# Rounding the gated layer's values and decayed scores into two parts for the value products

## The diff under test

The decayed scores (three tiles of 128x512 in a step) and the values (128x256) are each split. ScalarE copies the scores into an fp32r tile, GpSimd subtracts it from the scores; GpSimd does both for the values. The value products are then three fp32r matmuls for each of the three float32 ones. GpSimd's mask is issued later in the step, and ScalarE's decay exponentials come behind the norm's logarithm and square root. Three waits of TensorE are made finer: the first two gate heads wait for one of the norm's two banks, the first two score products don't wait for the copies of the values, and the third does. In the softmax layers the moments of batch elements 1 and 2 are taken at the end of the layer ahead, the square roots three slots earlier, and a weight load and a residual part move by a slot. At the end of the gated layer the normalised rows go to another tile.

```diff
-    t["gb"] = {"l1a": (32, 32, 0)}
+    t["gb"] = {"l1a": (32, 32, -32)}
...
-WEIGHT_SLOTS = {20: 0, 32: 1, 49: 2, 66: 3}
+WEIGHT_SLOTS = {22: 0, 32: 1, 49: 2, 66: 3}
...
-        12: [("m", b, 2)] + [("r", b - 1, 0)] * c["full"],
-        13: [("r", b - 1, k) for k in range(2) if k == int(c["full"]) or (k and b == BATCH)],
+        12: [("m", b, 2), ("r", b - 1, 0)],
+        13: [("r", b - 1, 1)] * (c["full"] or b == BATCH),
...
+            def low_parts(g, b):
+
+                E.to(L, g * BATCH + b)
+                E.need("py", 0)
+                E.need("rk", 2)
+                v = lvs[:, b, :] if g % 2 else lv
+                E.link(pool.tensor_copy(lvh, v))
+                E.sig(pool.tensor_tensor(v_low(g, b), v, f32(lvh), ALU.subtract), "vs")
+                for j in range(3):
+                    E.need("mh", j + 1)
+                    at = slice(j * 512, (j + 1) * 512)
+                    E.sig(pool.tensor_tensor(lMl[:, at], lM[:, at], f32(lMh[:, at]), ALU.subtract), "ml")
...
                 for b in range(BATCH):
                     step = g * BATCH + b
-                    main(b)
                     if b == 0:
                         weights(g - 1, step - 1, "pg", 1, 7)
...
                     if step:
                         lows(step - 1)
+                    main(b)
...
                     if step:
                         rests(step - 1)
+                    low_parts(g, b)
...
                         E.sig(act.activation(lsg, lsg, ACT.Ln, bias=1.0), "gl")
+
+                        for j in range(3):
+                            E.need("mm", j + 1)
+                            E.sig(act.activation(lMh[:, j * 512:(j + 1) * 512], lM[:, j * 512:(j + 1) * 512], ACT.Copy), "mh")
                         E.need("gl", 1)
                         E.sig(act.activation(lsg, lsg, ACT.Exp, scale=-1.0), "ge1")
...
                     for b in range(BATCH):
-                        decay(b)
                         if b or not first_group:
                             norm(g * BATCH + (b - 1))
+                        decay(b)
                         if b or not first_group:
                             his(g * BATCH + (b - 1))
                         gate(b)
...
+                if LAYERS[l + 1] in SOFTMAX:
+                    gather(l + 1, 1)
+                    gather(l + 1, 2)
                 E.to(l, BATCH - 1)
                 add_res(BATCH - 1, (4, 5), scl[:, 3:4])
...
-                gathers = {-4: 1, -3: 2, -2: 3, 45: 0}
+                gathers = {-5: 3, 45: 0}
...
-                    if -1 <= slot < 3 or 46 <= slot < 50:
-                        roots(3 if slot < 3 else 1, (slot + 1) % 47 % 4)
+                    if -4 <= slot < 0 or 46 <= slot < 50:
+                        roots(3 if slot < 0 else 1, (slot + 4) % 50)
...
-                        ins = rope(lk, PS[:, 2:3, 0:SEQ], 1)
+                        E.sig(rope(lk, PS[:, 2:3, 0:SEQ], 1), "rk", 1 if g % 2 == 0 else 2)
                         if g % 2 == 0:
-                            E.link(ins)
                             both = PS[:, 5, :].rearrange("p (t a d) -> p a t d", t=TT, a=2)
                             dve.tensor_copy(lv.rearrange("p (t d) -> p t d", t=TT), both[:, 0])
-                            ins = dve.tensor_copy(lvs[:, b, :].rearrange("p (t d) -> p t d", t=TT), both[:, 1])
-                        E.sig(ins, "rk")
+                            E.sig(dve.tensor_copy(lvs[:, b, :].rearrange("p (t d) -> p t d", t=TT), both[:, 1]), "rk")
...
+                        E.need("lnb", -1)
+                        wide(3, wg1, b, range(2))
+                        E.to(l, g * BATCH + b)
                         E.need("lnb", 0)
-                        E.sig(wide(3, wg1, b), "pg")
+                        E.sig(wide(3, wg1, b, range(2, GH)), "pg")
...
                         for j, (bank, kt, qt) in enumerate(((0, 0, 0), (1, 1, 1), (5, 0, 1))):
+                            if j == 2:
+                                E.need("rk", 2)
                             E.sig(pe.matmul(PS[:, bank, :].rearrange("p (h i) -> p h i", h=GH), lk[:, kt * P:(kt + 1) * P],
                                             q4[:, :, qt * P:(qt + 1) * P], start=True, stop=True), "ps")
...
-                        v = lvs[:, b, :] if g % 2 else lv
-                        pe.matmul(PS[:, 7, :], v[:, P:2 * P], lM[:, 512:1024], start=True, stop=False)
-                        E.sig(pe.matmul(PS[:, 7, :], v[:, 0:P], lM[:, 1024:1536], start=False, stop=True), "py")
+                        E.need("vs", 1)
+                        E.need("mh", 3)
+                        m = lambda part, j: part[:, j * 512:(j + 1) * 512]
+                        pairs = ((lMh, lvh), (lMh, v_low(g, b)), (lMl, lvh))
+                        for n, (part, vp) in enumerate(pairs):
+                            for kt, j in ((1, 1), (0, 2)):
+                                if n == 2:
+                                    E.need("ml", j + 1)
+                                ins = pe.matmul(PS[:, 7, :], vp[:, kt * P:(kt + 1) * P], m(part, j), start=(n == 0 and kt == 1),
+                                                stop=(n == 2 and kt == 0))
+                        E.sig(ins, "py")
                         E.need("res", 0)
-                        E.sig(pe.matmul(PS[:, 6, :], v[:, 0:P], lM[:, 0:512], start=True, stop=True), "py")
+                        E.sig(product(PS[:, 6, :], [(vp[:, 0:P], m(part, 0)) for part, vp in pairs]), "py")
```

More of the change, by code:

```diff
@@ L88, in _incs @@
     t["td"] = {s: (0, 2 * SOFTMAX[s]["turns"], 0) for s in soft}
-    for n, k in (("pq", 1), ("pk", 1), ("pg", 1), ("rq", 1), ("rk", 1), ("dex", 2), ("dsel", 1), ("ps", 3), ("mm", 3),
+    for n, k in (("pq", 1), ("pk", 1), ("pg", 1), ("rq", 1), ("rk", 2), ("dex", 2), ("dsel", 1), ("ps", 3), ("mm", 3), ("mh", 3), ("ml", 3), ("vs", 1),
                  ("py", 2), ("ge", 2), ("gl", 1), ("ge1", 1), ("gt", 2), ("sq", 2), ("sqh", 2), ("ql", 2), ("pss", 2), ("lnb", 2), ("rs", 2), ("zz", 2), ("ff", 2),
@@ L334, in build @@
         with nc.sbuf_tensor("sq_low_room", [P, 4608], F32):
-            with nc.sbuf_tensor("sq_low", [P, 1024], F32R) as sq_low_t:
-                sql = sq_low_t[:, :]
+            with nc.sbuf_tensor("m_low", [P, 1536], F32R) as m_low_t:
+                lMl = m_low_t[:, :]
+                sql = lMl[:, 0:1024]
+        with nc.sbuf_tensor("m_high_room", [P, 3072], F32):
+            with nc.sbuf_tensor("m_high", [P, 1536], F32R) as m_high_t:
+                lMh = m_high_t[:, :]
+        with nc.sbuf_tensor("v_low_room", [P, 8448], F32):
+            with nc.sbuf_tensor("v_low", [P, 256], F32R) as v_low_t:
+                lvl = v_low_t[:, :]
+        with nc.sbuf_tensor("v_high_room", [P, 10192], F32):
+            with nc.sbuf_tensor("v_high", [P, 256], F32R) as v_high_t:
+                lvh = v_high_t[:, :]
         with nc.sbuf_tensor("sq_high_room", [P, 7168], F32):
@@ L446, in build, with v_low @@
         wv1 = pair(wC, 4096, KT, 2 * P)
+        def v_low(g, b):
+            return wA[:, 4096 + b * 256:4096 + (b + 1) * 256] if g % 2 else lvl
         wg1 = pair(wC, 6144, KT, DIM)
@@ L899, in main @@
                     E.need("gb", 0)
-                    E.need("mm", 0)
+                    E.need("py", 0)
                     E.sig(pool.affine_select(out=ldd, in_=lgb, compare_op=ALU.is_ge, fill=-3.0e38, base=0,
@@ L1193, in decay @@
                             load_rows(g, b + 1)
-                        else:
-                            load_rows((g + 1) & (GROUPS - 1), 0)
+                        elif g < GROUPS - 1:
+                            load_rows(g + 1, 0)
                     def gate(b):
@@ L1255, in ln_moments, with ln_rows @@
                 E.link(ins)
-            def ln_rows(nb):
+            def ln_rows(nb, rows=xn):
                 v, y, a, w = nw[:, 0, :], nw[:, 1, :], nw[:, 2, :], nw[:, 3, :]
@@ L1267, in ln_rows @@
                 for t in range(TT):
-                    E.sig(dve.tensor_scalar(xn[:, t, :], x[:, xt(nb, t), :],
+                    E.sig(dve.tensor_scalar(rows[:, t, :], x[:, xt(nb, t), :],
                                             mv[:, t, 0:1], y[:, t:t + 1], ALU.subtract, ALU.mult), "xn")
@@ L1313, in next_norm, with gather @@
                     moments(*following(l, b))
+            def gather(l, nb):
+                if nb:
+                    E.to(l - 1, nb)
+                    E.need("res", 2)
+                else:
+                    E.to(l, 1)
+                    E.need("res", 0)
+                for t in range(TT):
+                    ins = dve.bn_stats(stats[:, t, :], x[:, 2 * nb + t, :])
+                E.link(ins)
+                for t in range(TT):
+                    ins = dve.bn_aggr(amv[:, max(nb - 1, 0), t, :], stats[:, t, :])
+                E.link(ins)
             def l0f(l):
@@ L1359, in ffn @@
                         ln_lo((b + 1) % 2)
```

(24 more changed lines are left out.)

## What the kernel has to compute

```python
def _L1_attn_ref(hidden_states, Wq, Wk, Wv, Wo, Wg, Win, dt_bias, A_log_bias, gnorm_w):
    H, KVH, D, CHUNK = (32, 8, 128, 128)
    ...
    q = _apply_rope(q, cos, sin)
    k = _apply_rope(k, cos, sin)
    ...
    dt = jax.nn.softplus(hidden_states @ Win.T + dt_bias)
    g = dt * -jnp.exp(A_log_bias)
    ...
    G = jnp.cumsum(gc, axis=-1)
    scores = jnp.einsum('bhnid,bhnjd->bhnij', qc, kc)
    decay = jnp.where(causal, jnp.exp(G[..., :, None] - G[..., None, :]), 0.0)
    y_intra = jnp.einsum('bhnij,bhnjd->bhnid', scores * decay, xc)
    ...        # y_inter: the state of the chunks before, decayed
    y = y / rms * gnorm_w
    y = y * (gate * jax.nn.sigmoid(gate))
    return y.reshape(B, L, H * D) @ Wo.T
```

## Baseline

| | before |
|---|---|
| median of three runs | 2043.77 us |
| the profiled execution's own time | 2047.71 us |
| its span | 2045.9 us |
| TensorE busy (matmul) | 1888.4 us, 92% |
| VectorE, ScalarE, GpSimd busy | 1334.2, 1070.9, 805.4 us |
| TensorE on the chain that ended last | 74% |
| 470 to 1320 us (gated layer): TensorE, VectorE, ScalarE, GpSimd busy, of 850 | 830.14, 618.38, 536.79, 327.64 us |
| granted TensorE clock there | 1.00 |
| a ScalarE copy of 128x512 (L1216), mean in the gated layer | 0.633 us |
| a GpSimd subtraction of 128x512 (L879), mean | 1.358 us |

### One profiled run, no edit

The page is one execution under the profiler, slowest core; times in us unless marked ns, Lnnn a source line. Parts: engine busy times, 40 slices in busy tenths (PEclk is TensorE's granted clock), DMA queues, the critical chain, the costliest instruction groups (busy, mean ns, idle before and its releaser), DMA issues.

```text
span 2045.9 us, 37716 instructions
## 1 busy us (share of the span) xinstructions
PE 1888.4 (92%) x14840; PEld 1525.4 (75%) x14840; DVE 1334.2 (65%) x2554; ACT 1070.9 (52%) x1912; POOL 805.4 (39%) x1080
## 2 busy tenths in 40 slices
PE   5789987899999999999999999988999979899997
PEld 5667765887888878788888888766777757677775
DVE  6676782655677777778777776655656635766753
ACT  3434552644666656666666566632555534244543
POOL 6799992741243433443343425474000335000001
PEclk8978998988999999999999999999999989899999
DMA  3100000201121211211121111011000111000001
GB/s 113 32 2 2 3 3 8 73 11 34 42 63 52 62 43 52 63 52 63 47 66 54 52 58 57 21 60 54 2 2 2 42 33 42 1 3 2 3 3 42
DMA packets 45679, 72.49 MB, mean 35 GB/s; under 512 B 4768, under 2 KB 14112, under 8 KB 45504
## 3 DMA queue, kind: packets, MB, share of 16 engines
q1 hardware_dynamic: 35248, 52.05, 8.1%
q10 hardware_dynamic: 9776, 17.44, 3.0%
q0 software_dynamic: 480, 0.60, 0.1%
HBM read 67.44 MB, written 2.23 MB: 34 GB/s over the span
## 4 chain that ended last, share of the span: by engine, by line
PE 74%; DVE 8%; ACT 7%; issue 5%; POOL 3%; DMA 1%; ACTq 1%; POOLq 0%; DVEq 0%; SPq 0%
PE PS L1747 44%; PE PS L2133 4%; PE PS L2009 4%; PE PS L1897 4%; PE PS L1971 3%; PE PS L1953 3%; ACT fa L1186 2%; PE PS L1991 2%; DVE small L1411 1%; PE PS L2144 1%; PE PS L2147 1%; PE PS L2145 1%; PE PS L1763 1%; PE PS L1919 1%; ACT fa L1168 1%
## 5 line engine op out<-in xcount | busy, mean ns | idle before, releaser
L1747 PE MATMUL PS<-wC,xT 128*128 128x256 f32 (+2 forms) x1776 | 301.9, 325 | 10.1 <-DVE xT L1521 5.0
L1055 ACT ACTIVATE fa<-PS 128x384 f32<-128x384 f32 (+1 forms) x384 | 181.5, 526 | 229.4 <-PE PS L1974 227.8
L1747 PEld LDWEIGHTS PS<-wC,xT 128*128 128x128 f32 x1776 | 257.5, 198 | 35.2 <-issue 12.1
L1411 DVE TENSOR_REDUCE small<-PS 128x3 f32<-128x384 f32 (+1 forms) x384 | 213.3, 598 | 68.3 <-PE PS L1953 66.2
L1747 PE MATMUL PS<-wC 128*128 128x512 f32 x768 | 192.5, 406 | 0.0
L674 POOL CAST wC<-stage 128x512 fp32r<-128x512 f32 x94 | 62.0, 659 | 292.4 <-PE PS L1747 230.7
L1747 PEld LDWEIGHTS PS<-wC 128*128 128x128 f32 x768 | 144.2, 188 | 43.8 <-issue 13.6
L886 POOL TENSOR_TENSOR wC<-fa,wC 128x512 fp32r<-128x512 f32 x64 | 89.5, 1418 | 190.7 <-ACT wC L1177 190.7
L1747 PE MATMUL PS<-xT,wC 128*128 128x256 f32 x1152 | 148.6, 288 | 4.1 <-ACT fa L1168 4.1
L1747 PE MATMUL PS<-rt,wC 128*128 128x256 f32 x1152 | 147.2, 286 | 4.9 <-ACT fa L1168 4.9
L799 POOL TENSOR_SCALAR small<-small 128x2 f32<-128x2 f32 x34 | 7.6, 224 | 364.5 <-DVE small L1305 320.7
(11 more groups left out here) (279 smaller groups left out, 3999.8 us busy)
## 6 DMA issues: line engine op xcount, KB each, us to landing
fa<-scratch_G ACTq DMA_DIRECT2D x66, 256.0 KB, 4.2
stage<-in_w_l1a_q SPq DMA_DIRECT2D x32, 256.0 KB, 3.3
stage<-in_w_l1a_g SPq DMA_DIRECT2D x32, 256.0 KB, 2.9
stage<-in_w_l1a_o SPq DMA_DIRECT2D x32, 256.0 KB, 3.3
stage<-in_w_l1a_kv SPq DMA_DIRECT2D x17, 256.0 KB, 3.3
stage<-in_w_l2a SPq DMA_DIRECT2D x12, 256.0 KB, 2.7
stage<-in_w_l3a SPq DMA_DIRECT2D x12, 256.0 KB, 2.7
x<-in_x SPq DMA_DIRECT2D x4, 512.0 KB, 9.9
```

Of the source, the lines that this page charges most:

```text
L1055: E.sig(act.activation(V.pt[:, 2 * (i % 2) + j, 0:cols], PS[:, j, 0:cols], ACT.Exp, scale=c["scale"]), "pt")
L1411: E.sig(dve.tensor_reduce(nm[:, o_ % 2, 0:n, h:h + 1].rearrange("p t h -> p (t h)"), PS[:, 2 + j, 0:384 if c["causal"] else 512].rearrange ...
L1747: ins = pe.matmul(dst, a, b_, start=(i == 0 and not begun), stop=(i == len(terms) - 1), skip_group_check=True)
```

## A guess before measuring

The prediction took TensorE to bound the gated layer, busy for 830 of 850 us at a granted clock of 1.00. Its terms summed as 2044 - 14 - 10 - 3 + 6 = 2023 us, between 2008 and 2041.

## Measured

The kernel now needs 2.0% more time.

The changed kernel takes 2085.46 us, median of four runs (2083.4 to 2086.99), against 2043.78 us for the kernel before (2039.29 to 2046.26, four runs). The ratio is 1.0205, with a 95% interval of 1.0187 to 1.0222: slower by 42 us, where 21 us of gain were forecast.

A forecast was written before the change was run, and what follows sets the result against it.

The forecast's parts named there:

- The value products: Gated layer, TensorE: nine fp32r matmuls, 2.12 us, replace products of 2.37 or 2.58 us; 0.43 us off a step, 14 in all.
- The finer waits: Gated layer, TensorE: most of 9.0 us waiting for the norm's logarithm and 6.6 for the value copies goes; 10 us gained.
- Moments a layer ahead: Head of three softmax layers: VectorE work is taken off there; 3 us gained.
- The wait for the last part of the scores: Gated layer, value products: TensorE waits for GpSimd's last subtraction, 0.1 to 0.3 us a step, 6 us in all.
- the sum of what comes: Gated layer, all added costs: a TensorE wait of 0.1 to 0.3 us a step, 6 us; later sigmoid and mask fall into idle time.
- the way to the other side: Group borders: GpSimd falls behind, delaying results' rests or values 1.1 us a step; 35 us, kernel 2052 us; slower given 0.09.

## Review

### Why the prediction was wrong

**The measured outcome and its main cause.** The change made the kernel 42 us slower (2085.5 against 2043.8 us) because GpSimd now subtracts the low parts of values and scores, 5 to 6 us a step, ahead of a weight chunk that used to come first. The chunk's stage buffer comes free 5.9 us later, the load of the next chunk starts only then, that chunk waits 3.2 us for it, and behind it stand the subtractions of the squares' low parts (the squares' rests), which TensorE's next work needs. They start 4.0 us late. In 11 of 32 steps, the borders, which are the last of a group or the second of an odd group, TensorE waits about 3 us for them. With the squares' subtractions moved ahead of the second chunk, and nothing else, the kernel took 2033.8 us; with the first chunk moved ahead of the new subtractions, 2043.9 us; with the split undone and the order left, 2030.1 us. It takes the split and the order together.

**The value products.** Forecast: nine fp32r products at 0.236 us in place of three float32 ones, which show as six halves at 0.43 us; 0.43 us less a step, 14 us in all. Its two readings of the step give 0.25 (2.37 us by the loads, less 2.12) and 0.46 (2.58 less 2.12), and whole steps bear out the second. It is right in the even groups' steps that no chunk delays: 26.9 us with the split, 27.4 without it. In the odd groups' it is half of that, 24.5 and 24.7 us, because the products wait there for the last part of the scores. Over the layer nothing of it was left even with the better order: 31 steps took 812.3 us with the split and 808.3 without it. The Trainium skill, page "FP8 and Floating Point Precision", section "TensorE Precision Notes", says that true FP32 takes four passes through the array. The trace comes near it: 0.86 us for a float32 product of 512 columns against 0.236 us for an fp32r one, 3.6 times as long.

**The finer waits.** Forecast: 10 us. With them and the later mask but without the split, 31 steps took 808.3 us against 819.3 before: 11 us. Right in size; no run took the finer waits apart from the later mask.

**Moments a layer ahead.** Forecast: 3 us, at the head of three softmax layers. Two of these lie behind the gated layer, and what lies there takes 730.0 us against 729.6: no gain. The gated layer's first scores come 6.7 us earlier (478.72 against 485.43), but TensorE's idle time ahead of them is in sum the same (75.9 and 75.7 us), and its 3940 matmuls there are busy for 402.8 us instead of 409.7. So the gain did not come out of waits, as the forecast had it. Why the matmuls took less time, no run took apart.

**The wait for the last part of the scores.** Forecast: 0.1 to 0.3 us a step. TensorE's products there waited 2.0 us in all, its weight loads 7.1. Right in size. Missed beside it: the layer's first step has no output products of a step before to cover the rounding of the scores, and waits 3.8 us for ScalarE; that step grew from 26.1 to 30.2 us. The last step waits 2.5 us in the same way.

**The step that failed** is the sum of what comes: "a wait of 0.1 to 0.3 us a step, 6 us in all". It priced GpSimd's new work by what follows in the same step, where it is nearly hidden, and not by what stands behind it in GpSimd's queue. The trace before had the numbers. At a border, 5.9 us of new work went in. The idle time ahead of the rests of the squares was 2.08 us, and moving the 1.1 us mask behind them gave little more. The load that follows the first chunk lands 3.1 us after that chunk is done, whenever that is. The forecast named this queue at the borders as the way to the other side, gave a slower kernel 9%, and priced it at 35 us of waits on the results' rests or the values. What came late was neither, but the rests of the squares, at 35.6 us of waits. The eleven steps lost 52 us, with the clock on top of the waits.

**The clock.** The forecast had no term for it. Behind ten of the eleven long waits the granted clock fell to half (at one of them 0.53 over 3.0 us, behind 4.3 us in which TensorE worked 0.76). With ten needless products put into each of the eleven long waits, one such stretch was left, 31 steps took 847.5 us instead of 860.2, and the kernel 2074.2 us: about 13 us of the loss are the clock's. The Trainium skill, page "TensorE: Matmul & The Clock Gate", section "What's actually happening", says that the array's clock has two levels, 1.2 GHz when idle and 2.4 GHz when busy; the trace agrees, with products of 256 columns 0.21 us apart right behind the wait, at half clock (24 of them from 1251.27, the last ones faster again), and 0.12 us apart otherwise.

**The load or the chunk.** With the first chunk moved ahead of the new subtractions, the squares' rests still stood behind the second chunk. Its load ran meanwhile and it waited for nothing; TensorE's waits on the squares' rests fell from 35.6 to 3.8 us, and the kernel took 2043.9 us. So the load, which starts only when the buffer is free, made the rests late; of the second chunk's own 2 us at most 0.8 counted, by an estimate from the rows of a border.

**What stays open.** What made the matmuls ahead of the gated layer faster in the changed kernel, and what the finer waits are worth without the later mask.

### What to carry to other kernels

An engine that is 40% busy may have no room where it counts: read its queue, in order, in the step with the most work in it, and compare the new work with the idle time ahead of the instruction that the bottleneck waits for. What feeds the bottleneck belongs ahead of preparation that nobody needs yet; this alone was worth 52 us. Work that is put ahead of an instruction which frees a buffer delays the load behind it too. A wait of TensorE that lets its clock fall costs more than its length: 3.9 us of wait and 1.6 of clock at an even group's border, 3.8 and 1.0 at the border from an odd group to an even one.

### What the runs showed of the hardware

More work made a kernel faster: ten fp32r products in each of eleven waits took 11 us off. GpSimd's three subtractions of 128x512 took 3.80 us in one step and 4.43 us at a border, where VectorE was splitting a weight chunk from two inputs (1.67 us) for part of the time. The Trainium skill, page "SBUF — State Buffer", section "SBUF: two separate sides", says that GpSimd and a VectorE operation with two SBUF inputs lock each other out of a shared pair of ports for a whole instruction; the 0.6 us go with that, but no run here took the two apart.
